# Layer 3 of a four-layer graph network: a quarter of the features gathered with the score rows, two tables stored from a double buffer by two queues, norms taken group by group in the node stage

## What was changed

- l3a writes `tab_both` (774 numbers a node: 516 of the destination half, 256 features, 2 zeros) from a buffer of two halves, and `tab_dst` from the same buffer; SyncE stores the first, GpSimd's queue the second. The rounds over groups are unrolled.
- Layer 2's last norm and layer 3's moments move into l3a, group by group: the first before the node products, each later one after VectorE has copied the turned slots of the group before it. Layer 2's product sums stay in `l2_out` until then.
- l3b gathers from `tab_both` in every fourth unit (slot 3) and SyncE writes the features of that unit to `feats_edges`; there is one such slot.
- l3c loads every fourth unit from `feats_edges` by SyncE and gathers the other three from `tab_both`, read as three rows of 258 numbers a node, with the index 3n + 2. ScalarE multiplies the second tile of each unit.

```diff
+BOTH = RING - 1
+FW = HA // 2
+assert 2 * FW == HA and D <= FW
...
-            center(step, h[:], None, moments, stats, var_ready)
-            for n in range(NB):
-                last = dve.scalar_tensor_tensor(h[:, n, :], h[:, n, :], stats[:, 0, n:n + 1], gamma[:], ALU.subtract, ALU.mult)
-            step(last)
-            dve.wait_ge(std_ready, 1)
-            step(dve.reciprocal(stats[:, 2, :], stats[:, 2, :]))
-            for n in range(NB):
-                last = dve.scalar_tensor_tensor(x[:, n, :], h[:, n, :], stats[:, 2, n:n + 1], x[:, n, :], ALU.mult, ALU.add)
-            step(last)
...
+        hidden = c["record"][:, 1].rearrange("p t w -> p (t w)")[:, 0:2 * TG * NR].rearrange("p (m j n) -> p m j n", m=2, j=TG)
         feats = sb("feats", [HD, 2, TG, NR])
-        dst_out = sb("dst_out", [NR, TG, HA])
-        feats_out = sb("feats_out", [NR, TG, D])
+        both_out = sb("both_out", [NR, 2, TG, 3 * FW])
...
-            with sp.Fori(0, groups) as g:
-                sp.wait_ge(rows_ready, at(g, 1, 1))
-                for tab, rows in ((b["tab_dst"], dst_out), (b["tab_feats"], feats_out)):
-                    sp.dma_start(tab.rearrange("(p b) d -> p b d", b=NB)[:, bass.ds(g * TG, TG), :], rows[:]).then_inc(rows_stored, 16)
-            sp.wait_ge(rows_stored, groups * 32)
+            for g in range(groups):
+                sp.wait_ge(rows_ready, g + 1)
+                sp.dma_start(b["tab_both"].rearrange("(p b) d -> p b d", b=NB)[:, g * TG:(g + 1) * TG, :],
+                             both_out[:, g % 2]).then_inc(both_stored[g % 2], 16)
+            for k in range(2):
+                sp.wait_ge(both_stored[k], (groups + 1 - k) // 2 * 16)
             sp.wait_ge(edge_row_loaded, 16 * H)
+
+        @block.gpsimd
+        def _(pool):
+            for g in range(groups):
+                pool.wait_ge(rows_ready, g + 1)
+                pool.dma_start(b["tab_dst"].rearrange("(p b) d -> p b d", b=NB)[:, g * TG:(g + 1) * TG, :],
+                               both_out[:, g % 2, :, 0:HA]).then_inc(dst_stored[g % 2], 16)
+            for k in range(2):
+                pool.wait_ge(dst_stored[k], (groups + 1 - k) // 2 * 16)
...
+            def spread(g, which):
+                act.wait_ge(var_ready, 2 * g + which + 1)
+                part = scales[:, which, g * TG:(g + 1) * TG]
+                act.activation(part, part, ACT.Sqrt).then_inc(std_ready, 1)
+
+            for which in range(2):
+                spread(0, which)
...
+                    if hd < 2 and g + 1 < groups:
+                        spread(g + 1, hd)
                     take_feats(g, hd)
-            each_round(act, groups, body)
+            for g in range(groups):
+                body(g)
...
+            def moments_of(of, which, nodes):
+                for n in nodes:
+                    last = dve.bn_stats(moments[:, which, n, 0:6], of[:, n, :])
+                step(last)
+                for n in nodes:
+                    last = dve.bn_aggr(moments[:, which, n, 6:8], moments[:, which, n, 0:6])
+                step(last)
+                part = slice(nodes[0], nodes[-1] + 1)
+                dve.tensor_scalar(scales[:, which, part], moments[:, which, part, 7], 1e-5, None, ALU.add).then_inc(var_ready, 1)
+                return part
+
+            def turn_over(g, which, part):
+                dve.wait_ge(std_ready, 2 * g + which + 1)
+                step(dve.reciprocal(scales[:, which, part], scales[:, which, part]))
+
+            def norm(g):
+                nodes = range(g * TG, (g + 1) * TG)
+                part = moments_of(h, 0, nodes)
+                for n in nodes:
+                    last = dve.scalar_tensor_tensor(h[:, n, :], h[:, n, :], moments[:, 0, n, 6:7], gamma[:], ALU.subtract, ALU.mult)
+                step(last)
+                turn_over(g, 0, part)
+                for n in nodes:
+                    last = dve.scalar_tensor_tensor(x[:, n, :], h[:, n, :], scales[:, 0, n:n + 1], x[:, n, :], ALU.mult, ALU.add)
+                step(last)
+                moments_of(x, 1, nodes)
+                turn_over(g, 1, part)
+
+            def fill(g):
+                for j in range(TG):
+                    n = g * TG + j
+                    wait_for(dve, turned, at(g, TG, 0))
+                    dve.tensor_scalar(slots[:, j, :], x[:, n, :], moments[:, 1, n, 6:7], scales[:, 1, n:n + 1],
+                                      ALU.subtract, ALU.mult).then_inc(filled, 1)
+
+            norm(0)
+            fill(0)
...
+                if g + 1 < groups:
+                    norm(g + 1)
+                    fill(g + 1)
                 for hd in range(H):
                     for j in range(TG):
                         n = hd * TG + j
                         dve.wait_ge(node_ps, at(g, H * TG, n + 1))
-                        if n == 0:
-                            wait_for(dve, rows_stored, at(g, 32, 0))
+                        if n == 0 and g >= 2:
+                            dve.wait_ge(both_stored[g % 2], g // 2 * 16)
+                            dve.wait_ge(dst_stored[g % 2], g // 2 * 16)
                         bank, cols = ps[0:NR, 6 + n % 2, :], slice(hd * ATT, (hd + 1) * ATT)
                         dve.tensor_copy(hid_src[0:NR, bass.ds(g * TG + j, 1), cols], bank[:, 0:ATT].unsqueeze(1))
-                        dve.tensor_tensor(dst_out[:, j, cols], bank[:, ATT:2 * ATT], ab1[:, cols], ALU.add)
-                        dve.tensor_copy(feats_out[:, j, hd * HD:(hd + 1) * HD], bank[:, 2 * ATT:2 * ATT + HD]).then_inc(node_taken, 1)
+                        dve.tensor_tensor(both_out[:, g % 2, j, cols], bank[:, ATT:2 * ATT], ab1[:, cols], ALU.add)
+                        dve.tensor_copy(both_out[:, g % 2, j, HA + hd * HD:HA + (hd + 1) * HD], bank[:, 2 * ATT:2 * ATT + HD]).then_inc(node_taken, 1)
...
+            def spill(i):
+                sp.wait_ge(got[BOTH], at(i, 16 * UT, 16 * UT))
+                sp.dma_start(b["feats_edges"][:, bass.ds(i * UT, UT), :], rows_both[:, :, HA:HA + D]).then_inc(spilled, 16)
+            each_round(sp, NIT, spill)
+            sp.wait_ge(spilled, 16 * NIT)
+
         @block.gpsimd
         def _(pool):
-            gather_rows(pool, b["tab_dst"], c["other"][:, 0], lambda k, j: rows[:, k, j, :], got, hid_ready, per=UT)
+            for u in range(NU):
+                k = u % RING
+                if u >= RING:
+                    pool.wait_ge(hid_ready, (u + 1 - RING) * UT)
+                    if k == BOTH:
+                        pool.wait_ge(spilled, u // RING * 16)
+                for j in range(UT):
+                    tile = u * UT + j
+                    pool.indirect_dma_start(rows_both[:, j, :] if k == BOTH else rows_own[:, k, j, :], None,
+                                            b["tab_both"] if k == BOTH else b["tab_dst"], bass.IndirectOffsetOnAxis(
+                        ap=c["other"][:, 0, tile:tile + 1], axis=0)).then_inc(got[k], 16)
...
+        def unit_got(eng, i, k):
+            eng.wait_ge(got[k], at(i, 16, 16) if k == BOTH else at(i, 16 * UT, 16 * UT))
+
         @block.sync
         def _(sp):
             sp.dma_start(bias[:], bcast_rows(t["L3_gnn_ab2"].rearrange("h o -> (h o)"), 128)).then_inc(bias_loaded, 16)
+
+            def load(i):
+                wait_for(sp, weighted_ready, at(i, RING, 0))
+                wait_for(sp, weighted_1, at(i, RING, 0))
+                sp.dma_start(rows[:, BOTH, :, 0:D], b["feats_edges"][:, bass.ds(i * UT, UT), :]).then_inc(got[BOTH], 16)
+            each_round(sp, NIT, load)
...
-            gather_rows(pool, b["tab_feats"], c["other"][:, 0], lambda k, j: rows[:, k, j, :], got, weighted_ready)
+            for u in range(NU):
+                k = u % RING
+                if k == BOTH:
+                    continue
+                if u >= RING:
+                    pool.wait_ge(weighted_ready, u + 1 - RING)
+                    pool.wait_ge(weighted_1, u + 1 - RING)
+                for j in range(UT):
+                    tile = u * UT + j
+                    pool.indirect_dma_start(rows[:, k, j, :], None, b["tab_both"].rearrange("n (k w) -> (n k) w", w=FW), bass.IndirectOffsetOnAxis(
+                        ap=b["feats_at"][:, tile:tile + 1], axis=0)).then_inc(got[k], 16)
...
+                    unit_got(act, i, k)
+                    for hd in range(H):
+                        part = slice(hd * HD, (hd + 1) * HD)
+                        last = act.activation(weighted[:, k, 1, part], rows[:, k, 1, part], ACT.Copy,
+                                              scale=score[:, bass.ds((i * RING + k) * UT + 1, 1), hd])
+                    last.then_inc(weighted_1, 1)
...
+                    lag = (i, k - BEHIND, acc, ps[0:NR, of_unit((k - BEHIND) % RING), 0:D + H], buckets[of_unit(k)], summed, added)
+                    adding = k >= BEHIND or not isinstance(i, int)
+                    if adding:
+                        add_tile(dve, 0, *lag)
```

(106 more changed lines are left out.)

## What the kernel has to compute

```python
# layer 2, its end: out is the aggregated messages times Wo plus bo
x2 = out + node_features
l2 = (x2 - mean(x2)) / sqrt(var(x2) + 1e-5) * gamma + beta
x = x + l2
# layer 3, for each of 4 heads (OUT_DIM 64, ATT_DIM 129)
h = relu(layernorm(x))
feats = relu(h @ W1 + b1) @ W2 + b2
hid = relu(concat(feats[row], feats[col], elem) @ A1 + ab1)      # row = src, col = dst
e1 = leaky_relu(hid @ A2 + ab2, 0.2)
w = exp(e1 - max(e1))
pooled = segment_sum(w * feats[col], row)
x = x + pooled / (segment_sum(w, row) + 1e-10)
```

## The kernel as it stood

| what | us |
|---|---|
| median of three runs | 4411.51 |
| profiled execution, its time | 4409.97 |
| its span in the profile | 4408.2 |
| l3a, first work of VectorE | 2840.87 |
| last group's table stores issued by SyncE | 3124.58 and 3125.03 |
| l3b, gathers start | 3142.7 to 3772.6 |
| l3c, gathers start | 3803.4 to 4362.6 |

### One profiled run, no edit

How to read it: one execution, slowest core, us unless ns; L and a number is a source line. 1 busy time by engine, 2 the same in 40 slices (tenths; PEclk the granted TensorE clock), 3 DMA queues, 4 the chain that set the end, 5 groups by cost and what they waited for, 6 DMA issues and landing times. The chain is left out here.

```text
span 4408.2 us, 75423 instructions
## 1 busy us (share of the span) xinstructions
PE 2824.2 (64%) x12873; PEld 1894.8 (43%) x12874; DVE 3088.0 (70%) x8645; ACT 1917.8 (44%) x8960; POOL 2518.9 (57%) x2429
## 2 busy tenths in 40 slices
PE   0310666566667546988984777488677777566664
PEld 0210444333334434666662444355455655343342
DVE  7886444455556745877877888722599999877776
ACT  2000444477774003555553666021499999300000
POOL 1787777377777776666660000000377777577774
PEclk9955555699999877999997999798899999766665
DMA  1111000233333116888883555000366666333333
GB/s 66 31 17 21 26 1 2 77 105 105 105 105 65 28 48 181 277 270 268 271 272 96 155 154 154 25 35 36 108 184 184 184 184 184 96 104 104 103 103 92
DMA packets 251029, 509.73 MB, mean 116 GB/s; under 512 B 63426, under 2 KB 134569, under 8 KB 249974
## 3 DMA queue, kind: packets, MB, share of 16 engines
q0 software_dynamic: 136224, 351.69, 29.2%
q1 hardware_dynamic: 114580, 154.28, 11.2%
q10 hardware_dynamic: 170, 3.20, 0.2%
HBM read 422.43 MB, written 86.51 MB: 115 GB/s over the span
## 5 line engine op out<-in xcount | busy, mean ns | idle before, releaser
L181 POOL DMA_INDIRECT l3b_rows<-tab_dst,edge_others x440 | 497.1, 1130 | 947.7 <-SPq L106 814.0
L246 POOL DMA_INDIRECT rec_src<-front_src_sorted,front_src_place x416 | 466.6, 1122 | 210.5 <-issue 130.4
L181 POOL DMA_INDIRECT l2a_rows<-tab_kv,edge_others x440 | 418.3, 951 | 229.7 <-issue 111.4
L1690 ACT ACTIVATE l3b_hid<-l3b_hid 128x129 f32<-128x129 f32 x1760 | 519.9, 297 | 36.7 <-DVE l3b_hid L1751 31.5
L1715 PE MATMUL l3b_ps<-l_hid_src,l3b_sel_turned 126*128 x1760 | 443.0, 394 | 141.4 <-DVE l3b_hid L1745 141.3
L181 POOL DMA_INDIRECT l_rows<-tab_h,edge_others x440 | 416.3, 946 | 188.6 <-issue 132.2
L1819 PE MATMUL l3c_ps<-l3c_weighted,l3c_sel 128*125 128x260 f32 x880 | 387.4, 591 | 205.5 <-DVE l3c_sel L237 102.1
L181 POOL DMA_INDIRECT l3c_rows<-tab_feats,edge_others x440 | 426.5, 969 | 133.9 <-issue 89.4
L1715 PEld LDWEIGHTS l3b_ps<-l_hid_src,l3b_sel_turned 126*128 126x128 f32 x1760 | 317.7, 190 | 230.1 <-issue 192.9
L1819 PEld LDWEIGHTS l3c_ps<-l3c_weighted,l3c_sel 128*125 128x125 f32 x880 | 224.3, 282 | 368.1 <-issue 331.5
L917 PE MATMUL l_ps<-l_rows,l_sel 128*125 128x257 f32 x880 | 249.4, 407 | 176.3 <-DMA l_rows<-tab_h,edge_others 142.8
(11 more groups left out here) (359 smaller groups left out, 6980.7 us busy)
## 6 DMA issues: line engine op xcount, KB each, us to landing
v_edges<-l2a_rows SPq DMA_DIRECT2D x220, 256.0 KB
l2c_rows<-v_edges SPq DMA_DIRECT2D x220, 256.0 KB, 2.7
l_rows<-tab_h,edge_others POOLq DMA_INDIRECT x440
l2a_rows<-tab_kv,edge_others POOLq DMA_INDIRECT x440, 4.6
l3b_rows<-tab_dst,edge_others POOLq DMA_INDIRECT x440
l3c_rows<-tab_feats,edge_others POOLq DMA_INDIRECT x440, 2.8
rec_src<-front_src_sorted,front_src_place POOLq DMA_INDIRECT x416
tab_dst<-l3a_dst_out SPq DMA_DIRECT2D x5, 1259.8 KB
```

What stands on the lines that cost most here:

```text
L181: pool.indirect_dma_start(rows(k, j), None, table, bass.IndirectOffsetOnAxis(ap=index[:, tile:tile + 1], axis=0)).then_inc(got[k], 16)
L246: pool.indirect_dma_start(rec, bass.IndirectOffsetOnAxis(ap=place[:, k:k + 1], axis=0), records[:, k, :], None).then_inc(group_done[n % 2] ...
L1690: last = act.activation(units, units, ACT.Copy, accum_out=score[:, bass.ds((i * RING + k) * UT + j, 1), hd])
```

## Measured

The edit saved 3.5% of the run time.

After the change the kernel takes 4257.09 us (median of four runs, 4248.05 to 4261.27) against 4411.91 us before (median of four, 4409.82 to 4414.06): a ratio of 0.9646, 95% interval 0.9629 to 0.9663. The profiled execution has a span of 4253.2 us, 155.0 less than before.

A forecast was written before the change was run, and what follows sets the result against it. The prediction took GpSimd's gathers to set the pace of l3c, with l3a's opening and the hand-over to l3b also deciding. Sum: 4411.5 - 138 - 29 + 6 + 3 = 4254 us, 8 times in 10 between 4222 and 4298.

The forecast's parts named there:

- pooling loop: In l3c GpSimd sets the pace; with 330 gathers instead of 440, 1.91 us a unit, 420 us: minus 138 us.
- The other engines could follow: In l3c the engines besides GpSimd keep up, as layer 2's value loop of the same shape took 1.68 us a unit.
- fear that TensorE would be tight: In l3c TensorE needs 1.77 us a unit: 139.8 us in 79 units at a granted clock of 0.67.
- The opening of the node stage: At the start of l3a the weights load from near 2811 instead of 2840.8, beside a norm: minus 29 us.
- the load end last: In the opening of l3a the weight load, some 14.5 us, outlasts the norm of five nodes, about 12 us.
- Four norms between VectorE's two tasks of a group: In l3a the other norms delay node copies some 3 us a group, which takes back the earlier fills' gain: zero.
- The hand-over to the scores: From l3a's last store to l3b's first gather, 17.7 us before; last group's bytes grow 1.9 to 3.2 MB: plus 6 us.
- The scores loop: In l3b VectorE is 100% busy; wider rows and spills raise the DMA share from 0.67 to about 0.8: plus 3 us.
- The strongest way to the other side: Each of l3b's 55 rounds waits 3.5 us for the shared slot, TensorE holds l3c at 2.4 us a unit: about 4420 us.

## Review

### Why the prediction was right, and which of its terms were off

The prediction was 4254 us, with 4222 to 4298 as the range; the kernel took 4257.1.

**The main cause: a quarter of the gathers is gone from GpSimd's queue in the pooling loop.** The prediction held that GpSimd sets the pace of that loop with one gather per 1.27 us, so that 330 gathers instead of 440 would take 420 us instead of 559. The loop took 417.5 us, 141.7 less than before, which is nine tenths of the kernel's 155 us. Gathering the fourth unit again, with all else kept, took the loop back to 552.5 us and the kernel to 4382.6 us, with VectorE only 62% busy. So the gathers that went away are worth 135.0 us of the 141.7 with the rest of the change in place, and 117.9 us (559.2 less 441.3) without ScalarE's share of the multiplies.

**The other engines could follow, with ScalarE's help.** The step that took layer 2's value loop (1.68 us a unit of two tiles) as proof that the others could follow held: the loop came to 1.90 us a unit, with GpSimd at 1.88 and VectorE busy 78%. With VectorE doing both multiplies again, and the quarter still loaded by SyncE, the loop took 441.3 us and the kernel 4275.1. The share of ScalarE, one of a unit's two multiplies, is thus a real but second term: it is worth 23.8 us here and at most some 7 us while all rows are gathered. The prediction did not price it apart. Its fear that TensorE would be tight at 1.77 us a unit did not come true: at the granted clock of 0.91 it was busy 129.8 us in 105 units, 1.23 each.

**The opening of the node stage: sized 29 us, measured 30.6.** The weights now start to load 29 us earlier, at 2811.4 instead of 2840.8, beside the norm of five nodes. The size was right, but the order in it was not: the prediction had the load end last, while VectorE came to the biases at 2826.09 without waiting for it. Its own norm and the fill of the slots ended last, by some 0.2 us if the load again took the 14.4 us that it took before (an estimate), and that norm had first waited 3.07 us for gamma, a load that the prediction left out. What pays is that the other norms are out of TensorE's way: with the norms of all five groups ahead of the products TensorE waited 39.65 us after the biases had landed, and the kernel took 4281.0 us, 23.9 more, although the load started as early.

**Four norms between VectorE's two tasks of a group: sized zero, measured +3.0 us.** The prediction set two halves of some 3 us a group against each other, 12 us each for four groups: the norms hold up VectorE's node copies, and the normalised slots of a group are filled earlier, before the node copies of the group in front of it. The five groups took 265.7 us before, 268.7 after, and 255.7 with all norms moved ahead of the products. So the norms among the products take 13.0 us. The other half is worth 10.0 us, but that is the early fills together with the second half of the store buffer and the unrolled rounds, which no run takes apart. Beside the norms VectorE stood 29.3 us in eight waits for square roots, which ScalarE takes in its order between the activations; how much of the 13.0 us that is was not measured.

**The hand-over to the scores: sized +6 us, measured +12.5. This is the term that was mis-sized.** The prediction let two queues carry 3.2 MB nearly as fast as one had carried 1.9 MB. But in the wait before the change the DMA share already stood at 0.32 with 128 GB/s: five of sixteen engines, kept fully busy. At that rate 1.29 MB more are 10 us. With both tables on one queue the hand-over took 29.0 us instead of 30.6 (one run), so the second queue neither cost nor saved anything of weight; with each store also cut into 112 and 13 partitions it took 15.0 us at a share of 0.77 in a window over the stores, and the kernel 4238.8 us. The Trainium skill, "DMA: Bandwidth & Descriptors", section "Why a DMA increments its semaphore by 16 and not by 1", says that a copy uses the largest number of engines, up to 16, that divides the slowest dimension of both of its sides: for 125 partitions that is 5, and this case's share of 0.32 agrees, as do its packets, of which five are under way at once, and sixteen after the cut at 112. The section "Rules for kernel authors" of the same page of the Trainium skill advises against two transfers to disjoint partition halves, since both would use all sixteen engines anyway, and for one transfer of 128 partitions instead; for 125 partitions the run differs, 15.0 us against 29.0, and the measurement decides.

**The scores loop: sized +3 us, measured 0.0.** Its gathers lasted 629.9 us before and after. The DMA share rose from 0.67 to 0.80, as the prediction had it, but VectorE was busy in 200 of 200 us both times, and the slot that wide gather and spill share held nothing up: GpSimd waited 0.6 us in all for the spills, SyncE's writes of the features to `feats_edges`. The strongest way to the other side had no part: neither its wait of 3.5 us a round in that slot nor its 2.4 us a unit in the pooling loop, which took 1.90. Its price was also added up wrongly: 55 x 3.5 = 193 us and 220 x 0.49 = 108 us on top of 4254 are some 4550 us, not 4420.

That the total is nearer than its parts is luck, as the errors stand on both sides: 3.7 us more gain in the pooling loop, 1.6 in the opening and 3 in the scores loop, against 6.5 more cost in the hand-over, 3.0 in the groups and some 2 us in stretches that the change does not touch.

### What to carry to other kernels

Where one engine issues gathers back to back and the others have time, count gathers, not bytes: an instruction here took 0.95 us at the median for 256, 516 or 774 numbers a row, so let an earlier gather of the same index bring along what a later stage needs, provided that the earlier stage has DMA share left and is bound by something else. Relieving the first engine makes the second limit matter, so size it too: the same ScalarE share was worth at most 7 us before the relief and 24 after. At a stage's last store look at the DMA share: a flat 0.32 while all engines waited meant five DMA engines here, and another cut of the partitions shortened the wait by 14.0 us, another queue did not.

### What the hardware showed that I had not expected

- A store of 125 partitions kept 5 of 16 DMA engines busy (share 0.32, 126 GB/s, five packets under way at once); the same bytes cut at partition 112 ran at a share of 0.77 and 263 GB/s in the window over the stores, issue time included.
- TensorE's granted clock was higher in the two faster pooling loops: 0.86 at 398 matmuls in 200 us with both multiplies on VectorE and 0.91 at 425 after the change, against 0.67 at 316 before it and 0.63 at 320 with all units gathered. It is a mean over its two levels, 1.2 and 2.4 GHz. The mean matmul of l3c went from 585 ns before to 448 after (from 4000 to 4200 in both). Busy time alone would have told the opposite: it was highest, 147.5 us in 200, where the clock was lowest. The Trainium skill, "TensorE: Matmul & The Clock Gate", section "What's actually happening", says that the throttled level is the default and activity releases it; the two faster loops agree, the two slower ones stand in the reverse order. What the clock by itself was worth in this loop was not tried.
- Wider rows did not lengthen the gather instruction: 947 ns at the median for 3096 bytes a row, 948 for 2064, 946 for 1024 before the change and for 1032 after it. In the scores loop, though, 45% of the gathers took more than 1.0 us, most of them 1.32, in equal part for 3096 and 2064 bytes (49 of 110 and 150 of 330), and the mean was 1.13 us against 0.96 in the pooling loop. What lengthens them there is not shown.
